# New issue orders for the last part of an eight-core attention and expert layer

## What was changed

The lists get a new order on every engine. In the preparation the order of the filter's parts on TensorE changes (first half before second half), the second `square` moves from behind the four bias products to behind the first, the rounding of weight piece 3 (`hw3`) moves from ScalarE to GpSimd, and VectorE makes the remainder of piece 10 in the preparation instead of in step 1, and that of piece 3 in step 1 instead of step 0. On ScalarE the table load stands before `round` instead of behind it. In the steps, the names `outt` and `down0` stand for nothing, before and after.

```diff
--- before.py
+++ after.py
@@ -1567,9 +1567,29 @@
         return [slice(0, E)] if t < TT - 1 else [slice(0, E // 2), slice(E // 2, E)]
 
 
-PREP = {'pe': "turn low00 low10 low01 low11 square0 bias0 bias1 bias2 bias3 square1", 'dve': "lw0 wol0 lw9 lw7 wol1 lw1 lnbb lw11 fix0 lw2 wol2 wol3 lw5 fix1 newton0 newton1 rest newton2 newton3 addb", 'act': "onb onat woh0 woh1 hw9 hw3 hw7 hw2 woh2 hw0 hw1 woh3 filt0 filt1 root0 hw10 root1 round table", 'pool': "hw5 hw11 hw8 hw4 start hw6"}
-LOW_AT = {0: (6, 8, 3), 1: (4, 10), 2: ()}
-ORDER = {'pe': ("k out h2 turnx down0 outt gat down oproj up v", "out turnx oh h2 gat outt down0 down up k oq oproj v", "turnx oh oprod h2 turnl downl gat down up k oproj v cols oq"), 'dve': ("rest addx lw sum top stats norm tri norm2 gate keep", "addx htl ohtl top rest kv sum stats kadd gate norm norm2 qadd vadd keep", "aql htl addx top gatel sum stats ohtl kadd norm gate norm2 kv keep qadd vadd acol lowout"), 'act': ("round n1t gat uph exps grown", "n1t hth gat ohth round exps sq grown", "n1t hth ohth n1tl expsl gat wout exps sq qt grown aqh"), 'pool': ("rstd rr", "rstd summed rr krot keep", "rstd keep rr krot summed qrot")}
+PREP = {
+    'pe': "turn low00 low01 low10 low11 bias0 square0 square1 bias1 bias2 bias3",
+    'dve': "lnbb lw9 lw1 wol0 lw0 lw7 wol1 wol2 lw11 lw2 wol3 lw5 fix0 fix1 lw10 newton0 newton1 rest newton2 newton3 addb",
+    'act': "onat woh0 woh1 woh2 onb hw9 hw1 hw7 hw0 woh3 filt0 hw2 hw10 filt1 root0 root1 table round",
+    'pool': "hw4 hw5 hw8 hw11 hw3 start hw6"}
+LOW_AT = {0: (6, 8), 1: (3, 4), 2: ()}
+ORDER = {
+    'pe': (
+        "out k outt turnx gat v down oproj up h2 down0",
+        "outt out down0 turnx oh h2 gat down up k oproj oq v",
+        "turnx h2 oh oprod turnl downl gat down up k oproj v cols oq"),
+    'dve': (
+        "rest addx sum top tri lw stats norm norm2 gate keep",
+        "addx htl ohtl top rest kv sum stats kadd gate norm norm2 qadd vadd keep",
+        "htl aql addx top gatel sum stats ohtl kadd norm gate norm2 keep qadd kv vadd acol lowout"),
+    'act': (
+        "round n1t gat exps uph grown",
+        "n1t ohth gat hth round exps sq grown",
+        "n1tl n1t ohth gat hth exps expsl wout sq qt aqh grown"),
+    'pool': (
+        "rstd rr",
+        "keep summed rstd rr krot",
+        "rstd rr keep krot summed qrot")}
 
 
 def step_order(engine, s):
```

## The computation

```python
x = L0_attn_a_query
x = x + attn_a(_layernorm(x), Wq, Wk, Wv, Wout, ...)          # ends in: attn (filtered, normed) @ Wout
x = x + ffn(_layernorm(x), router_w, down_w, up_w)
x = x + attn_b(_layernorm(x), ln_w, ln_b, W_in, b_in, W_out, b_out)
x = x + ffn(_layernorm(x), router_w, down_w, up_w)

def attn_b(X, ...):
    h = _layernorm(X, ln_w, ln_b)
    Q, K, V = jnp.split(h @ W_in + b_in, 3, axis=-1)
    Q, K = _rope_half(Q), _rope_half(K)
    A = jnp.sum(_cos_sim(K) * V, axis=-2)
    return (A[:, None, :] * Q) @ W_out + b_out + X

def ffn(x, ...):
    weights = softmax(x @ router_w.T)
    gate = weights * topk_mask(weights, 2)
    return sum over e of gate[e] * (silu(x @ down_w[e].T) @ up_w[e].T)
```

## Baseline

| | |
|---|---|
| median of 3 runs | 584.21 us (583.38 to 584.72) |
| profiled execution: span of its slowest core | 581.1 us |
| spans of its cores | 576.0 to 581.1 us |
| mean granted TensorE clock, by core | 0.970 to 0.982 |
| busy: TensorE, VectorE, ScalarE, GpSimd | 88%, 74%, 52%, 62% of the span |
| the last part | from 418.8 us to the end |

### Its profile

One profiled execution on the slowest core, in us unless ns is written; L12 is line 12 of the kernel. 1 busy time (PEld: TensorE's weight loads), 2 busy tenths in 40 slices (PEclk: granted clock), 3 DMA queues, 4 the chain that ended last, 5 costly groups with the idle time before them and its releaser, 6 DMA issues. The chain is left out here.

```text
span 581.1 us, 9284 instructions; the slowest of 8 cores (576.0 to 581.1 us)
## 1 busy us (share of the span) xinstructions
PE 510.8 (88%) x3504; PEld 287.8 (50%) x3504; DVE 429.5 (74%) x631; ACT 301.4 (52%) x460; POOL 361.8 (62%) x253
## 2 busy tenths in 40 slices
PE   2699899698989999799999899998785899999875
PEld 1587676333423544224444245443444677866653
DVE  5776396588989777858778986756169899988545
ACT  2263221575776768477766668588563323332211
POOL 2240359679899999998489671977140145666620
PEclk9999899999999999989999999999997999999878
DMA  7916913620700714200906700000030920100000
GB/s 191 294 56 230 232 45 127 144 39 1 182 2 2 200 37 104 78 0 15 223 1 150 251 1 2 1 1 1 28 81 22 257 85 19 37 2 1 0 1 36
DMA packets 30162, 46.18 MB, mean 79 GB/s; under 512 B 5443, under 2 KB 17347, under 8 KB 30118
## 3 DMA queue, kind: packets, MB, share of 16 engines
q1 hardware_dynamic: 28822, 43.36, 27.5%
q10 hardware_dynamic: 1296, 2.23, 1.1%
HBM read 33.51 MB, written 12.06 MB: 78 GB/s over the span
## 5 line engine op out<-in xcount | busy, mean ns | idle before, releaser
L688 DVE TENSOR_REDUCE nm<-score 128x2 f32<-128x1024 f32 (+3 forms) x140 | 151.7, 1112 | 37.1 <-PE score L670 21.1
L1310 ACT ACTIVATE plain<-score 128x1024 f32<-128x1024 f32 (+1 forms) x112 | 97.5, 901 | 34.9 <-PE score L1100 18.6
L1364 POOL TENSOR_TENSOR base<-base,plain 128x2048 f32<-128x2048 f32 x22 | 99.6, 4527 | 13.5 <-PE acc L1120 9.1
L1100 PE MATMUL score<-q,k 98*128 98x512 bf16 (+7 forms) x384 | 88.1, 330 | 5.8 <-DVE nm L688 2.3
L1162 DVE TENSOR_TENSOR base<-base,plain 128x1536 f32<-128x1536 f32 (+1 forms) x30 | 62.4, 2080 | 9.5 <-PE acc L1120 4.2
L1310 ACT ACTIVATE base<-score 128x1024 f32<-128x1024 f32 x48 | 48.7, 1027 | 19.8 <-PE score L1106 14.1
L670 PE MATMUL score<-k,q 48*128 48x512 bf16 (+3 forms) x336 | 49.4, 334 | 6.0 <-DVE nm L688 2.7
L1120 PE MATMUL acc<-plain,vg 128*32 128x512 f32 (+3 forms) x576 | 50.8, 464 | 1.2 <-ACT plain L1310 1.1
L1100 PEld LDWEIGHTS score<-q,k 112*128 112x128 bf16 (+1 forms) x384 | 28.3, 98 | 43.3 <-DVE nm L688 17.2
L670 PEld LDWEIGHTS score<-k,q 48*128 48x128 bf16 x336 | 13.6, 93 | 48.9 <-issue 21.2
L1466 POOL TENSOR_TENSOR m_rstd<-m_rstd,m_half 128x1 f32<-128x1 f32 x10 | 6.4, 636 | 49.0 <-DVE m_rstd L1462 49.0
(11 more groups left out here) (302 smaller groups left out, 1183.9 us busy)
## 6 DMA issues: line engine op xcount, KB each, us to landing
q<-piece_scratch SPq DMA_DIRECT2D x32, 192.0 KB, 4.7
k<-piece_scratch SPq DMA_DIRECT2D x32, 192.0 KB, 5.9
piece_scratch<-n_pieces SPq DMA_DIRECT2D x12, 256.0 KB, 3.8
piece_scratch<-raws SPq DMA_DIRECT2D x6, 512.0 KB, 4.3
raws<-in_W_in SPq DMA_DIRECT2D x4, 768.0 KB, 11.0
q<-in_query SPq DMA_DIRECT2D x8, 256.0 KB, 5.0
v_scratch<-ys ACTq DMA_DIRECT2D x8, 256.0 KB, 3.9
vg<-v_scratch SPq DMA_DIRECT2D x4, 512.0 KB, 6.6
```

The costliest lines, as they stand in the source:

```text
L688: return vec.tensor_reduce(out, src, AX.X, ALU.max, negate=True)
L1100: mm = nc.tensor.matmul(banks[x][:, y], kst[n % SLOTS][c, place_, j * P:(j + 1) * P], qst[n % SLOTS][c, place_, h * HALF + t0:(h + 1) * HA ...
L1310: nc.scalar.activation(tile_of(n, v)[:, heads[0]:heads[-1] + 1, t0:HALF].rearrange("p (b a) t -> p b a t", a=each), score[k % RING][:, :, ...
L1364: nc.gpsimd.tensor_tensor(total, total, tile_of(n, v)[:, :, t0:HALF], ALU.add)\
```

## A guess before measuring

It took TensorE to bound the last part from the fourth step on, and VectorE and its waits the preparation before. Gains of 3.3 and 0.6 us less 0.5 made 3.4 us, predicting 580.7 us, range 578.3 to 583.4.

## Measured

Run time stayed within half a per cent, up by 0.23%.

The changed kernel takes 585.25 us (median of 20 runs), the kernel before 584.12 us (median of 20 runs beside them). The ratio is 1.0023, with a 95% interval of 1.0013 to 1.0033: about 1.3 us slower, where 3.4 us less was forecast.

A forecast was written before the change was run, and what follows sets the result against it.

The forecast's parts named there:

- The first output product starts 3.3 us earlier: Start of the last part: VectorE's list starts near 422.7 instead of 425.21, so the first output product gains 3.3 us.
- One low weight less in step 0 brings 0.6 us: Step 0, ahead of the first norm: three low weights took 2.07 us; one less gives another 0.6 us.
- The steady steps stay as they are, TensorE bounds them: From the fourth step on: TensorE has no gaps, 8.00 us busy of 8.00, so new orders on other engines bring nothing.
- ScalarE's new order costs 0.5 us: Gate transpose copied before the last tile's exponentials, 0.28 us; tokens' high half behind other copies, about 0.2 us; 0.5 subtracted.
- The first output product may leave the low clock: First output product, 4.96 us against 2.77 later: a shorter TensorE gap may return up to 2.2 us, little counted.
- Sum: 3.3 + 0.6 - 0.5: Whole last part: earlier start plus one low weight less, minus ScalarE's new copy order, gives 3.4 us gained.
- Slower if GpSimd's order held up the norms of the steady steps: Five steady steps: norms 0.7 us later each, start gain only 2 us, giving 585.7 us; slower by over 0.2%: chance 0.07.

## Review

### Why the prediction was wrong

The change made the kernel slower by 0.23% (585.25 against 584.12 us), where 3.4 us less was forecast. The main cause is in steps 8 and 9 of the last part. GpSimd's residual addition was moved behind a root that waits for VectorE, and VectorE's product of k and v behind two other operations. Together they let GpSimd and VectorE work on SBUF at the same moments: the first move slows three small operations of the gate (0.73 to 2.28 us in all), the second brings GpSimd's sum beside the remainder of the output weight (1.43 us, and 0.68 with that move taken back). The six VectorE operations concerned grew from 4.44 to 5.20 us, and TensorE's gap ahead of the K product of tile 6 from 3.09 to 4.05 us. Behind the longer gap the granted clock fell to 1.2 GHz for about 3.3 us on six of eight cores, and the K and V products of that tile took 7.4 us instead of 5.87. Runs show it from both sides: either move taken back from the changed kernel gives 582.21 and 581.90 us (ratios to the kernel before 0.9961 and 0.9969), both moves alone on the old kernel make it slower by the ratio 1.0029, and with TensorE kept busy in the gap by unused transposes the products take 5.87 us again on all cores.

The profiled executions add up. From the first transpose of the last part to the end of the last VectorE operation the changed kernel took 0.9 us more (means of the cores), which is 4.3 us away from the 3.4 us less of the forecast: 1.6 us because the start gained less, 0.7 us for the order of VectorE in the first steps, 0.3 us for a low clock in the steady steps on half of the cores, and 2.1 us for the gap and the clock of tile 6; ScalarE's cost and the rest took 0.4 us less than forecast.

Point by point:

- *The first output product starts 3.3 us earlier.* The mechanism was right, the size was off: it starts 1.7 us earlier (20.83 to 19.12 us, mean of the cores). The term took the low weights at about 0.65 us each, as most of them went before; that one beside GpSimd's rounding had taken 1.09 us (the remainder of an output weight at 425.89) was left out, and the change gives GpSimd one piece more to round. On core 1 the first seven operations took 5.75 us from 423.53 to 429.28, where 4 weights at 0.66 and 3 at 0.60 us make 4.4, while GpSimd rounded its five pieces; and ScalarE's first copy came 0.5 us late, because the four transposes in front ran at the low clock (1.09 against 0.63 us). That GpSimd is to blame for the first part was read from the trace and not tried alone.
- *One low weight less in step 0 brings 0.6 us.* Right: with the new preparation and the old step orders, the gain at the K product of tile 0 is 2.3 us against 1.7 at the first output product. In the changed kernel the new order of VectorE in the first steps takes about 0.65 us of it back, as the timelines of step 1 show (3.79 against 3.14 us).
- *The steady steps stay as they are, TensorE bounds them.* Right, apart from a low clock on some cores (a mean granted clock of 0.60 from 462 to 466 us on core 4): from the K product of tile 0 to the end of the V product of tile 5 it was 64.5 us on all cores, and is 64.5 on four and 65.1 on four.
- *ScalarE's new order costs 0.5 us.* Too much: 0.28 us for the gate's copy was 0.03 (from the end of the last router product to the reciprocal 0.85 before, 0.88 after, on core 1), and 0.2 us for the high half was 0.06 (from the V product of tile 6 to the K product of tile 7, 3.67 us before, 3.73 after).
- *The first output product may leave the low clock.* It didn't: 5.02 us, as 4.96 before. TensorE idled 5.0 us in front of it by the new trace, where it was 5.15 before.
- **The step that failed** is the one that isn't in the sum: "Sum: 3.3 + 0.6 - 0.5". It holds no term for the new order of VectorE and GpSimd in the steps without an output product. I had read there only whether an operation waits for another, found the same operations in both lists, and took their lengths as fixed. They aren't fixed, and this stage has TensorE waiting for VectorE (2.02 us idle ahead of the K product of tile 6), unlike the steady one. What it costs is 0.96 us of gap and 1.2 us of clock as a mean of the cores.
- *Slower if GpSimd's order held up the norms of the steady steps.* The right engine and the wrong place and way: no norm of the steady steps came late enough to matter.

Open: why the clock falls on six of eight cores of the changed kernel, and, with both moves alone on the old kernel, on two of the four cores that have the same gap of 4.06 us. TensorE's idle time in the gap is no answer: in all it was 2.4 us on the cores with the fall and on those without. None of the 42 cores with a gap of 3.70 us or less, in the profiles of six kernels, had it at this place.

### What to carry to other kernels

Before moving an operation in GpSimd's list, look at what VectorE does at the new place: if it has two inputs in SBUF there, count the overlap as waiting, short operations above all (0.21 us became 0.67), and count it as lost when TensorE waits for VectorE in that stage. Two lists with the same operations aren't equally long. And look at TensorE's gaps: a gap made 1 us longer cost up to 2.5 us on a core, since the clock fell with it.

### What the runs showed of the hardware

- Granted clock: around the end of a stretch of 4.05 us in which TensorE had two short groups of work and 2.0 us of idle time at a stretch, it fell from 2.4 to 1.2 GHz on six of eight cores, between 0.1 us ahead of the next matmul and 1.4 us behind it (matmuls of 128x512 at 0.40 us went to 0.63). Filled with transposes, the same stretch left no low clock on any of eight cores.
- Vector operations with both inputs in SBUF took up to 0.75 us more beside GpSimd operations of 128x256 or 128x512 (m_wol 1.43 for 0.68 us, m_ga 0.91 for 0.35), nothing more beside one of 128x1 (m_gt 0.22), and those with an input in PSUM nothing (0.69 us with and without).
- A move that costs little alone can cost with another. On the old kernel, with a gap of 3.09 us, GpSimd's swap alone gave 2.94 to 3.51 us and both moves 3.69 to 4.06. On the changed kernel, with both moves and 4.05 us, the gap was 3.15 to 3.18 us without VectorE's move and 2.77 to 2.79 without GpSimd's swap.
